# Layer 3's two products of split float32r parts, and one path for the attention columns of W0

**Profile.** How to read it: one execution, slowest core, us unless ns; L and a number is a source line. 1 busy time by engine, 2 the same in 40 slices (tenths; PEclk the granted TensorE clock), 3 DMA queues, 4 the chain that set the end, 5 groups by cost and what they waited for, 6 DMA issues and landing times. The chain is left out here.

```text
span 205.1 us, 3936 instructions; the slowest of 8 cores (200.6 to 205.1 us)
## 1 busy us (share of the span) xinstructions
PE 190.3 (93%) x1385; PEld 164.4 (80%) x1394; DVE 140.9 (69%) x395; ACT 136.0 (66%) x424; POOL 107.3 (52%) x134
## 2 busy tenths in 40 slices
PE   7999899999999899888999999999999989889970
PEld 4688698888877668666989999999999768778760
DVE  0625998957876898889898792322124697998884
ACT  2237765998989879899989987996573732222210
POOL 7002650454497669655964429965402352655623
PEclk9999999999999999999999999999999999999997
DMA  5999930000050000000000000000000000000033
GB/s 133 283 307 320 324 123 0 3 0 0 16 193 5 0 2 3 0 0 3 2 0 3 0 0 3 0 0 3 0 0 2 3 0 0 0 0 3 0 104 102
DMA packets 5557, 9.95 MB, mean 49 GB/s; under 512 B 545, under 2 KB 4001, under 8 KB 5154
## 3 DMA queue, kind: packets, MB, share of 16 engines
q1 hardware_dynamic: 5106, 9.38, 14.4%
q10 hardware_dynamic: 432, 0.33, 0.8%
HBM read 8.66 MB, written 1.05 MB: 47 GB/s over the span
## 5 line engine op out<-in xcount | busy, mean ns | idle before, releaser
L339 POOL TENSOR_TENSOR hT_lo<-he,hT_hi 128x512 fp32r<-128x512 f32 x16 | 20.4, 1295 | 12.0 <-ACT hT_hi L420 11.8
L429 ACT ACTIVATE m<-m,top 128x128 f32<-128x128 f32 x48 | 18.7, 400 | 2.4 <-DVE top L724 2.4
L850 DVE SCALAR_TENSOR_TENSOR he<-he,ps 128x512 f32<-128x512 f32 x16 | 10.7, 684 | 13.1 <-ACT he L420 12.7
L957 PE MATMUL ps<-wout_hi,hT_lo 128*128 128x258 f32 x64 | 18.5, 289 | 0.0
L957 PE MATMUL ps<-hT_hi,wh_lo 128*128 128x256 f32 x64 | 18.3, 286 | 0.0
L959 PE MATMUL ps<-wout_hi,hT_hi 128*128 128x258 f32 x64 | 18.1, 282 | 0.0
L959 PE MATMUL ps<-hT_hi,wh_hi 128*128 128x256 f32 x64 | 18.1, 282 | 0.0
L958 PE MATMUL ps<-wout_lo,hT_hi 128*128 128x258 f32 x64 | 18.0, 282 | 0.0
L958 PE MATMUL ps<-hT_lo,wh_hi 128*128 128x256 f32 x64 | 17.9, 280 | 0.0
L724 DVE TENSOR_REDUCE top<-m 128x2 f32<-128x256 f32 (+1 forms) x16 | 8.4, 547 | 13.3 <-ACT m L420 13.2
L353 POOL TENSOR_TENSOR sm_a<-sm_a,s1rec 128x512 f32<-128x512 f32 x8 | 8.3, 1040 | 17.5 <-DVE s1rec L793 17.5
(11 more groups left out here) (191 smaller groups left out, 636.6 us busy)
## 6 DMA issues: line engine op xcount, KB each, us to landing
xt<-in_x_t SPq DMA_DIRECT2D x4, 256.0 KB, 6.2
xn<-in_x_n SPq DMA_DIRECT2D x4, 256.0 KB, 9.6
raw_wh<-in_weights SPq DMA_DIRECT2D x1, 1024.0 KB, 12.8
wffn<-in_att_rows SPq DMA_DIRECT2D x1, 1024.0 KB, 15.1
...
```

The costliest lines, as they stand in the source:

```text
L339: nc.gpsimd.tensor_tensor(g.hT[1][:, h], g.he[:, h % 2].rearrange("p (c n) -> p c n", c=C), f(g.hT[0][:, h]), ALU.subtract).then_inc(S["h_ ...
L429: made = nc.scalar.activation(m[:, k], m[:, k], ACT.Exp, bias=small(0)[:, k:k + 1], scale=-1.0, accum_out=small(1)[:, k:k + 1])
L850: V.scalar_tensor_tensor(g.he[:, h % 2], g.he[:, h % 2], -1.0, g.bank(h % 2), ALU.add, ALU.max).then_inc(S["h_f"], 1)
L957: T_.matmul(dst, a[1], b[0], start=start, stop=False)
```

**Old kernel.**

| | before |
|---|---|
| median of 3 executions | 207.25 us (205.64 to 207.3) |
| the profiled execution's own time | 207.23 us |
| its span (slowest core) | 205.1 us |
| TensorE busy | 190.3 us (93%) |
| VectorE busy | 140.9 us (69%) |
| ScalarE busy | 136.0 us (66%) |
| GpSimd busy | 107.3 us (52%) |
| 165 to 200 us: TensorE, VectorE busy | 31.3 us, 30.9 us |
| 60 to 100 us: TensorE, ScalarE busy | 36.9 us, 35.8 us |

**Reference program.**

```python
def _L0_gnn_ref(x, adj, W, a_src, a_dst):
    Wh = jnp.einsum('bnd,de->bne', x, W)
    e_src = jnp.einsum('bnd,d->bn', Wh, a_src)
    e_dst = jnp.einsum('bnd,d->bn', Wh, a_dst)
    logits = e_src[:, :, None] + e_dst[:, None, :]
    ...
    return jnp.einsum('bnm,bmd->bnd', attn, Wh)

def _L3_gnn_ref(x, adj, W, b):
    Wi, Wj = (W[:, :Din], W[:, Din:])
    mi = jnp.einsum('bkd,od->bko', x, Wi)
    mj = jnp.einsum('bkd,od->bko', x, Wj)
    a = adj.astype(x.dtype)
    deg = a.sum(axis=1)
    return deg[None, :, None] * (mi + b) + jnp.einsum('ij,bjo->bio', a, mj)

x = _layernorm(x + _L0_gnn_ref(...), axis=-1)   # x: (64, 128, 256), adj: (128, 128)
x = _layernorm(x + _L1_gnn_ref(...), axis=-1)
x = _layernorm(x + _L2_gnn_ref(...), axis=-1)
x = _layernorm(x + _L3_gnn_ref(...), axis=-1)
```

**Patch.** mj and mi of Layer 3 become products of split float32r parts. W3 is split by ScalarE (W3_hi) and GpSimd (W3_lo); x3 transposed is copied out of PSUM by ScalarE (hi), and VectorE subtracts that from the PSUM bank (lo). The first product of Layer 0 uses for every pair the weights W0 with two appended attention columns; before, pair 0 used the bare W0_in and got its attention columns by a small product of its own, wc. VectorE makes these columns straight from PSUM instead of from ScalarE's copy att0. One more matmul of zeros runs ahead of the work. All five order lists but SyncE's are new; shown are parts of them.

```diff
@@ ORDER, parts @@
 ORDER = {engine: [x.split(".") for x in text.split()] for engine, text in {
     "PE": """
-        wh_0.0 wh_1.0 wc.0 g0a.0 wh_0.1 wh_0.2 pt0.0 wh_1.1 av0.0 wh_1.2 g0a.1 g0a.2 wh_0.3 wh_1.3 pt0.1 x1T.0 pt0.2 g0a.3
...
-        g2a1.0 x2T.1 o.2 er.1 p2.3 p3.3 wo.2 g2a0.1 g2a1.1 o.3 g2d0.0 g2d1.0 wo.3 x2T.2 er.2 gx0.0 g2a0.2 g2a1.2 x2T.3 gx1.0
-        er.3 g2d0.1 g2d1.1 hT0.0 g2a0.3 g2a1.3 g2d0.2 g2d1.2 gx0.1 hT1.0 gx0.2 gx1.1 gx1.2 g2d0.3 hT0.1 hT1.1 hT0.2 hT1.2
...
-        o3T.2 f2.0 o3T.3 f1.1 f1.2 f2.1 f2.2 f1.3 x3T.0 f2.3 mj.0 mi.0 x3T.1 mj.1 mi.1 am.0 x3T.2 am.1 mj.2 x3T.3 mi.2 am.2
...
+        wh_0.0 wh_1.0 g0a.0 wh_0.1 wh_1.1 pt0.0 wh_0.2 av0.0 wh_1.2 g0a.1 g0a.2 wh_0.3 wh_1.3 x1T.0 pt0.1 pt0.2 g0a.3 av0.1
...
+        g2a1.0 x2T.1 o.2 er.1 p2.3 p3.3 wo.2 g2a0.1 g2a1.1 o.3 g2d0.0 g2d1.0 wo.3 gx0.0 x2T.2 er.2 gx1.0 x2T.3 g2a0.2 g2a1.2
+        er.3 hT0.0 g2d0.1 hT1.0 g2d1.1 g2a0.3 g2d0.2 g2a1.3 g2d1.2 gx0.1 gx0.2 gx1.1 gx1.2 g2d0.3 hT0.1 hT1.1 hT0.2 hT1.2
...
+        o3T.2 f1.1 av3.3 f2.1 o3T.3 f1.2 f2.2 f1.3 f2.3 x3T.0 mj.0 x3T.1 mi.0 am.0 mj.1 x3T.2 mi.1 am.1 mj.2 x3T.3 mi.2 am.2
...
     "DVE": """
...
-        av3.2 av3.3 f2.0 n2.0 n2b.0 n3.0 f2.1 n2.1 f2.2 n3b.0 n2b.1 n3.1 n2.2 f2.3 n3b.1 n2b.2 n3.2 n2.3 mi.0 n3b.2 n2b.3 n3.3
-        mi.1 am.0 n3b.3 am.1 n4.0 n4.1 mi.2 am.2 n4b.0 n4b.1 n4.2 mi.3 n4b.2 am.3 n4b.3""",
+        g3c.3 pt3.3 f2.0 n2.0 av3.3 n2b.0 f2.1 n2.1 n3.0 n2b.1 f2.2 n3.1 n3b.0 n2.2 f2.3 x3T.0 n2.3 n3b.1 n2b.2 n3.2 x3T.1
+        mi.0 am.0 n3b.2 n2b.3 n3.3 x3T.2 mi.1 n3b.3 am.1 n4.0 n4.1 mi.2 x3T.3 am.2 n4b.0 n4.2 n4b.1 mi.3 n4b.2 am.3 n4b.3""",
...
     "POOL": """
...
+        hh0.2 hh1.2 hh0.3 hh2.1 hh3.1 hh2.2 hh3.2 hh1.3 hh2.3 W3.0 hh3.3 b2.0 b2.1 b2.2 n2.0 b2.3 n2.1 n3.0 n3.1 b3.0 n2.2
...
@@ -111,11 +111,17 @@
 
 
         W0, W0_in = sb("w0", [P, C, D + 2]), sb("w0_in", [P, C, D])
-        Wo, wffn = sb("wo", [P, C, D]), sb("wffn", [P, 4 * C * D])
+        Wo = sb("wo", [P, C, D])
+
+        with nc.sbuf_tensor("wffn", [P, 4 * C * D], F32) as wffn:
+            pass
+        sb("ffn", [P, 2 * C * D])
+        W3_lo = sb("w3_lo", [P, C, 2 * D], F32R)
+        W3_hi = sb("w3_hi", [P, C, 2 * D], F32R)
 
         raw_Wqkv, *WQKV = parts("wqkv", [P, 3, C, D])
         W1, W2 = (wffn[:, k * C * D:(k + 1) * C * D].rearrange("p (c d) -> p c d", c=C) for k in range(2))
-        W3 = wffn[:, 2 * C * D:].rearrange("p (c d) -> p c d", c=C)
+        raw_W3 = wffn[:, 2 * C * D:].rearrange("p (c d) -> p c d", c=C)
         raw_Wout, *WOUT = parts("wout", [P, H2 * C, D + 2])
         raw_Wh, *WH = parts("wh", [P, H2, C, D])
 
@@ -178,6 +183,7 @@
 
                 g.wh3, g.m3, g.p3 = at(i, 12, "wh3", [P, G, D + 2]), at(i, 6, "m3", half), at(i, 6.5, "p3", half)
                 g.ob, g.cT, g.hid = at(i, 8, "ob", flat), at(i, 9, "cT", halves), at(i, 10, "hid", halves)
+                g.x3T = at(i, 4, "x3T_hi", halves, F32R), at(i, 5, "x3T_lo", halves, F32R)
                 g.x3d, g.mj, g.xo = at(i, 11, "x3d", flat), at(i, 2, "mj", flat), at(i, 3, "xo", flat)
 
                 g.top0, g.top2, g.top3 = top0[:, i], top2[:, i], top3[:, i]
@@ -324,6 +330,11 @@
                     nc.gpsimd.tensor_tensor(WH[1][:, h], raw_Wh[:, h], f(WH[0][:, h]), ALU.subtract).then_inc(S["Wh_lo"], 1)
                 return fn
 
+            def W3_low(g):
+                pool.wait_ge(S["W3_hi"], 1)
+                nc.gpsimd.tensor_tensor(W3_lo[:].rearrange("p c d -> p (c d)"), raw_W3.rearrange("p c d -> p (c d)"),
+                                        f(W3_hi[:].rearrange("p c d -> p (c d)")), ALU.subtract).then_inc(S["W3_lo"], 1)
+
             def Wout_low(h):
                 def fn(g):
                     k = slice(C * h, C * h + C)
@@ -433,15 +444,10 @@
             def wh_(b):
                 def fn(g):
                     act.wait_ge(S["wh_ps"], g.pe(f"wh_{b}"))
-                    if g.first:
-                        copy(g.wh[:, b, 0:D], g.bank(b, slice(0, D))).then_inc(S["wh"], 1)
-                    else:
-                        copy(g.wh[:, b], g.bank(b, slice(0, D + 2))).then_inc(S["wh"], 1)
+                    copy(g.wh[:, b], g.bank(b, slice(0, D + 2))).then_inc(S["wh"], 1)
                 return fn
 
             def W0_(g):
-                act.wait_ge(S["att0_ps"], 1)
-                copy(att0[:].rearrange("p k d -> p (k d)"), ps[:, 2 * NG - 1]).then_inc(S["att0"], 1)
                 act.wait_ge(S["W0_in"], 16)
                 copy(W0[:, :, 0:D], W0_in[:]).then_inc(S["W0_all"], 1)
 
@@ -456,6 +462,10 @@
                     act.wait_ge(S["Wh_in"], 16)
                     copy(WH[0][:, h], raw_Wh[:, h]).then_inc(S["Wh_hi"], 1)
                 return fn
+
+            def W3_high(g):
+                act.wait_ge(S["W3_in"], 16)
+                copy(W3_hi[:].rearrange("p c d -> p (c d)"), raw_W3.rearrange("p c d -> p (c d)")).then_inc(S["W3_hi"], 1)
 
             def Wout_high(h):
                 def fn(g):
@@ -463,11 +473,6 @@
                     act.wait_ge(S["Wout_in"], 32)
                     copy(WOUT[0][:, k, 0:D], raw_Wout[:, k, 0:D]).then_inc(S["Wout_hi"], 1)
                 return fn
-
-            def wc(g):
-
-                act.wait_ge(S["wc_ps"], 1)
-                copy(g.wh[:, :, D:D + 2], ps[:, 2 * NG - 2, 0:2 * G].rearrange("p (b k) -> p b k", b=G)).then_inc(S["wc"], 1)
 
             def g0b(g):
                 act.wait_ge(S["z0_ps"], g.all)
@@ -612,7 +617,7 @@
 
             def x3T(g):
                 act.wait_ge(S["x3T_ps"], g.all)
-                copy(g.cT[:].rearrange("p c n -> p (c n)"), g.bank(0)).then_inc(S["x3T"], 1)
+                copy(g.x3T[0][:].rearrange("p c n -> p (c n)"), g.bank(0)).then_inc(S["x3T"], 1)
 
             def mj(g):
                 act.wait_ge(S["mj_ps"], g.all)
@@ -647,11 +652,11 @@
                 chain[0] += 1
 
             def W0_(g):
-                dve.wait_ge(S["att0"], 1)
+                dve.wait_ge(S["att0_ps"], 1)
                 dve.wait_ge(S["W0_in"], 16)
                 for k in range(2):
                     for c in range(C):
-                        product(W0_in[:, c], att0[:, k], W0[:, c, D + 1 - k:D + 2 - k], -1.0 if k else -SLOPE0)
+                        product(W0_in[:, c], ps[:, 2 * NG - 1, k * D:(k + 1) * D], W0[:, c, D + 1 - k:D + 2 - k], -1.0 if k else -SLOPE0)
                 dve.wait_ge(S["chain"], chain[0])
                 dve.sem_inc(S["W0a"], 1)
 
@@ -900,6 +905,12 @@
                 dve.wait_ge(S["y3"], g.all)
                 stats(g, 3, g.ob)
 
+            def x3T(g):
+
+                dve.wait_ge(S["x3T"], g.all)
+                V.tensor_tensor(g.x3T[1][:].rearrange("p c n -> p (c n)"), g.bank(0), f(g.x3T[0][:].rearrange("p c n -> p (c n)")),
+                                ALU.subtract).then_inc(S["x3T_lo"], 1)
+
             def mi(g):
                 dve.wait_ge(S["mi_ps"], g.all)
                 dve.wait_ge(S["ob3"], g.all)
@@ -979,34 +990,15 @@
 
             def wh_(b):
                 def fn(g):
-                    if g.first:
-                        pe.wait_ge(S["W0_in"], 16)
-                    else:
-                        pe.wait_ge(S["W0a"], 1)
-                        pe.wait_ge(S["W0_all"], 1)
-                    if g.i == NG - 1 and b == 0:
-
-                        pe.wait_ge(S["wc"], 1)
-                    if g.i == NG - 1 and b == 1:
-
-                        pe.wait_ge(S["att0"], 1)
+                    pe.wait_ge(S["W0a"], 1)
+                    pe.wait_ge(S["W0_all"], 1)
                     pe.wait_ge(S[f"xt_in{g.i}"], 16)
-                    natural(g, b, 0, D if g.first else D + 2, g.xt, b, W0_in if g.first else W0).then_inc(S["wh_ps"], 1)
-                return fn
-
-            def wc(g):
-                pe.wait_ge(S["W0a"], 1)
-
-                for b in range(G):
-                    for c in range(C):
-                        made = T_.matmul(ps[:, 2 * NG - 2, 2 * b:2 * b + 2], g.xt[:, c, node(b)], W0[:, c, D:], start=c == 0, stop=c == C - 1)
-                made.then_inc(S["wc_ps"], 1)
+                    natural(g, b, 0, D + 2, g.xt, b, W0).then_inc(S["wh_ps"], 1)
+                return fn
 
             def g0a(g):
                 if g.first:
                     pe.wait_ge(S["masks"], 1)
-                if g.first:
-                    pe.wait_ge(S["wc"], 1)
                 pe.wait_ge(S["wh"], g.act("wh_1"))
                 edges(g, g.wh, mask_r[:, 0:G]).then_inc(S["z0_ps"], 1)
 
@@ -1215,9 +1207,13 @@
 
             def m(n, half, bank):
                 def fn(g):
-                    pe.wait_ge(S["x3T"], g.all)
+                    if g.first:
+                        pe.wait_ge(S["W3_lo"], 1)
+                    pe.wait_ge(S["x3T_lo"], g.all)
                     for b in range(G):
-                        made = natural(g, bank, b * D, D, g.cT, b, W3[:, :, half * D:(half + 1) * D])
+                        for c in range(C):
```

(68 more changed lines are left out.)

**Outcome.** New time over old: 1.0054, so slower.

The changed kernel takes 207.84 us (median of 9 executions, 207.47 to 207.92), the kernel before 207.12 us (9 executions, 205.64 to 207.3). The ratio is 1.0054 with a 95% interval of 1.0028 to 1.0081: slower by half a per cent, and clear of its uncertainty. The profiled execution took 207.58 us.

The account below looks back on a forecast made before the run. From 165 to 200 us TensorE (31.3 us busy) and VectorE (30.9 of 35) were both taken to bound Layer 3's stretch. Start -0.4, reordering -0.5 and last stage +0.3 gave about -0.6 us: 206.7 us, range 204.6 to 209.2 us.

Parts of the forecast that it names:

- The products of mj and mi get faster by 0.07 us each: Layer 3: three split float32r products take 0.36 us against 0.43 us; 32 products save 2.2 us of TensorE.
- VectorE's four low parts cost 0.7 us each: Last stage: low parts out of PSUM, 2.7 us of VectorE, partly filling a 1.33 us gap; net 0 to +0.7 us.
- The start gains 0.4 us: Layer 0 start: wh waits about 1.5 us, but the separate attention product falls away; g0a about 0.4 us sooner.
- The reordering between 60 and 100 us gives 0.5 us: Between 60 and 100 us, where TensorE idles 3.1 us, reordering may give some tenths; -0.5 us taken.
- The strongest case for slower: VectorE has no room; all four low parts and their waits land on the end, +2.7 us, about 210 us.

**Why the prediction was wrong.**

The forecast was 206.7 us, -0.6 us, and the kernel went the other way, to 207.84 us, +0.7 us. The time lies within the stated range of 204.6 to 209.2 us; the direction is wrong.

The main cause of the outcome is the new order lists. Two kernels with the same code and the same work, both with the new start and without the split of Layer 3, take 205.95 us with the orders of before and 207.81 us with the new ones, +1.9 us. That outweighs the gain of the start, 1.2 us. The split adds nothing to it: without it the changed kernel takes 207.81 us, with it 207.84 us.

Term by term:

- **The products of mj and mi get faster by 0.07 us each, 2.2 us in all.** Right in mechanism and nearly in size. From its first feed-forward product to its last product TensorE took 39.6 us with plain products in the new orders, and 37.8 us with the split products but without VectorE's low parts of x3, so 1.8 us arrive.
- **VectorE's four low parts cost 0.7 us each, and most of what TensorE gains is given back in the last stages, net 0 to +0.7 us, +0.3 us taken.** Right, at the lower end: each took 0.66 to 0.69 us, leaving them out shortened the kernel by 1.8 us (206.02 us), and the split as a whole moved the median by 0.03 us. The split of the weights W3 by ScalarE and GpSimd is part of that 0.03 us, so it fell into slack as said.
- **The start gains 0.4 us, since g0a, the first pair's attention logits, starts that much sooner.** Right in sign and in the step named, mis-sized in the gain: on the slowest cores g0a starts 0.37 us sooner (12.04 us in place of 12.41 us), but the start alone brought the kernel from 207.15 to 205.95 us, 1.2 us. The forecast stopped at g0a. Behind it the slowest cores of the kernel before still ran TensorE at half pace (four matmuls in 1.06 us, with the new start in 0.61 us), so the first product of attention and values stands at 15.99 us in place of 17.27 us on the slowest core. Why the half pace ends sooner is open. On quick executions of the kernel before, 3 of 13, there is nothing to gain: they took 205.5 to 205.7 us.
- **The reordering between 60 and 100 us gives 0.5 us, and nothing is put down for the new lists elsewhere.** This is the step that failed. TensorE does idle less between 60 and 100 us (1.6 us after, 3.1 us before), but the kernel keeps none of it, and the lists as a whole cost 1.9 us. Up to the first feed-forward product they cost 0.86 us. A wait at 24 us is 0.86 us longer, where two tiny VectorE instructions now both fall under GpSimd's, and five new waits of 0.18 to 0.31 us, 1.2 us in all, use up the 1.1 us that TensorE waits less between 60 and 100 us. From the first feed-forward product on they cost another 1.0 us (39.6 against 38.6 us); there each of two f2 stages (the second feed-forward product) stands right behind its own f1 (the first) and waits 0.93 us for ScalarE's relu. The forecast looked only at the stretch with known idle time and gave the new lists credit for it, without laying the old and new lists of the other stretches beside each other. That f1.2 f2.2 f1.3 f2.3 had taken the place of f1.2 f2.1 f2.2 f1.3 in TensorE's list was in the diff.
- **The strongest case for slower** was a VectorE without room, +2.7 us. It isn't what happened: the low parts cost 1.8 us, and the products paid them.

That the lists cost 1.9 us is shown by runs; which places in them do it is read from the traces, and no run changed one such place alone. With the last stages put back in the old order and the split undone the kernel took 207.34 us, and a wait of 1.15 us that neither set of lists has alone appeared where the two were joined.

The stall of VectorE's tiny scalings is the kind that the Trainium skill (Advanced Engine Details and Errata, VectorE Performance Modes) describes: VectorE's second SBUF port is shared with GpSimd, and instructions of GpSimd and VectorE's two-port ones block each other. The trace agrees as far as it goes: such a scaling of 2 values a partition took 0.23 us alone and 1.12 to 1.16 us under GpSimd's work, with its end at the end of GpSimd's instruction. That the scalings used both ports, no run shows.
